# Flamingo cross-attention and expert layer on one core: value projection without padding columns, reciprocals widened by GpSimd, one eviction for one PSUM bank, mask loads ahead of gate broadcasts

## The diff under test

The value weight loses its zero columns: two products of 64 columns per step (in place of 256) write the values densely, and two VectorE operations of 64 partitions each add the bias and spread the heads into `vmain`, whose zero places are set once at the start. The widening of the reciprocals moves from a ScalarE copy to a GpSimd product with ones, behind the mask conversion in GpSimd's step. The two copies out of `bank_c` become one of 512 columns into `wT`, which takes over the places of `ct`. The gate broadcasts of steps 55 to 61 are issued right behind the mask load of their step, ahead of the prior and context loads, where they stood behind all loads of the step. Five of the first group's gate operations on VectorE come one step earlier. The layout of the input weights on the host follows.

```diff
--- before.py
+++ after.py
@@ -68,7 +68,8 @@
 EXP_MASK = 0x7F800000
 ROOT_SEED = 0x5F3759DF
 W0_COLS = 3 * P + 4 + 4
-W1_COLS = 4 * HALF * STRIP // 2 + HALF * STRIP + 5 * P
+VCOLS = HALF * DH
+W1_COLS = 3 * VCOLS + 5 * P
 
 
 
@@ -94,9 +95,9 @@
         w0, w1 = sb("w0", [P, W0_COLS]), sb("w1", [P, W1_COLS])
         ident, wq_sb, wk_sb = (w0[:, k * P:(k + 1) * P] for k in range(3))
         bias_q, bias_k, gates_in, headmask = (w0[:, 3 * P + f:3 * P + l] for f, l in ((0, 1), (1, 2), (2, 4), (4, 8)))
-        wv_st = w1[:, 0:2 * HALF * STRIP].rearrange("p (e c) -> p e c", e=2)
-        bv_st = w1[:, 2 * HALF * STRIP:3 * HALF * STRIP]
-        wv_sb, wo_sb, remmask, bv_rows, bo_rows = (w1[:, 3 * HALF * STRIP + k * P:3 * HALF * STRIP + (k + 1) * P] for k in range(5))
+        wv_main = w1[:, 0:2 * VCOLS].rearrange("p (e c) -> p e c", e=2)
+        bv_main = w1[:, 2 * VCOLS:3 * VCOLS]
+        wv_sb, wo_sb, remmask, bv_rows, bo_rows = (w1[:, 3 * VCOLS + k * P:3 * VCOLS + (k + 1) * P] for k in range(5))
         eyes = sb("eyes", [P, 4 * (KMAIN + KREM)], F16)
         maskeye, maskeye_rem = eyes[:, 0:4 * KMAIN], eyes[:, 4 * KMAIN:4 * (KMAIN + KREM)]
         late = sb("late", [P, P + EXPERTS])
@@ -136,7 +137,6 @@
         mask_in, mask16 = sb("mask_in", [P, 2, 2 * P], I32), sb("mask16", [P, 2, 2 * P], F16)
         xn = sb("xn", [P, 2, D])
 
-        ct = sb("ct", [P, 2, 2 * P])
         qT = sb("qT", [P, 2, P])
         kT = sb("kT", [P, 2, KWIDE])
         kblk = sb("kblk", [P, 2, 4, KEYS])
@@ -148,7 +148,8 @@
         negmax, sums = sb("negmax", [P, 2, H]), sb("sums", [P, 2, H])
         rsum = sb("rsum", [P, 2, H])
         wmain, wrem = sb("wmain", [P, HALF // 2, P]), sb("wrem", [P, 2, P])
-        wT = sb("wT", [P, 2, 10, P])
+        wT = sb("wT", [P, 2, 12, P])
+        xnT, rexpT = wT[:, :, 10, :], wT[:, :, 11, :]
         rexp = sb("rexp", [P, H, DH])
         oT = sb("oT", [P, P])
         xb = sb("xb", [P, 2, D])
@@ -274,10 +275,12 @@
 
                 sp.dma_start(probT[:, p, :], fsideT[bass.ds(u, 1)].rearrange("o k s -> (o k) s")).then_inc(gT_ld[p], 16)
 
-            def reload(k, p, slot, with_ctx=True):
+            def reload(k, p, slot, with_ctx=True, chunk=None):
 
                 sp.wait_ge(mask16_ready, k + 1)
                 load_mask(k + 2, p)
+                if chunk is not None:
+                    widen(0, 0, chunk)
                 sp.wait_ge(w_ready, k + 1)
                 load_g(k + 2, p)
                 if with_ctx:
@@ -339,9 +342,7 @@
             for k in range(OUT - 2, B - 2):
                 if k == OUT:
                     keep(0, 0)
-                reload(k, k % 2, k % RING4, with_ctx=k < B - RING4)
-                if k > OUT:
-                    widen(0, 0, k - OUT - 1)
+                reload(k, k % 2, k % RING4, with_ctx=k < B - RING4, chunk=k - OUT - 1 if k > OUT else None)
             widen(0, 0, BLOCKS // CUT - 1)
             spread(1, 1)
             with sp.Fori(0, GROUPS // 2 - 1) as k:
@@ -396,7 +397,7 @@
                     pe.wait_ge(ct_copied, u + 1)
                     pe.wait_ge(ctx_ld[slot], loads * 16)
                     o = ps[:, bank_d, :]
-                    pe.matmul(o[:, 0:P], wq_sb[:], ct[:, up, 0:P], start=True, stop=True)
+                    pe.matmul(o[:, 0:P], wq_sb[:], xnT[:, up, :], start=True, stop=True)
                     pe.matmul(o[:, P:P + KWIDE], wk_sb[:], ctxT[:, slot, 0:KWIDE], start=True, stop=True).then_inc(qk_done, 1)
 
                 def project_v(u, slot):
@@ -409,7 +410,7 @@
                               start=True, stop=True)
                     for e in range(2):
                         rows = slice(KMAIN * e, KMAIN * e + KMAIN)
-                        last = pe.matmul(ps[rows, bank_v, 0:HALF * STRIP], ctxT[:, slot, KREM:KREM + KMAIN], wv_st[:, e, :], start=True, stop=True)
+                        last = pe.matmul(ps[rows, bank_v, 0:VCOLS], ctxT[:, slot, KREM:KREM + KMAIN], wv_main[:, e, :], start=True, stop=True)
                     last.then_inc(v_done, 1)
 
                 def turn_d(u, up):
@@ -695,21 +696,17 @@
                                    bias=bias_qs[:, 0:1]).then_inc(q_ready, 1)
                 if batch(t + 2) or batch(t - 2):
                     act.wait_ge(ct_done, t + 3)
-                if batch(t - 2):
-                    after(act, oT_ready, t - 3)
-                    act.copy(wT[:, p, 8:10, :].rearrange("p c k -> p (c k)"), ps[:, bank_c, 0:2 * P])
                 if batch(t + 2) or batch(t - 2):
+                    if batch(t - 2):
+                        after(act, oT_ready, t - 3)
                     after(act, qk_done, min(t + 1, B) if isinstance(t, int) else t + 1)
-                    cols = slice(0 if batch(t + 2) else P, 2 * P if batch(t - 2) else P)
-                    act.copy(ct[:, p, cols], ps[:, bank_c, 2 * P + cols.start:2 * P + cols.stop]).then_inc(ct_copied, 1)
+                    cols = slice(0 if batch(t - 2) else 2, 4 if batch(t - 2) else 3)
+                    act.copy(wT[:, p, 8 + cols.start:8 + cols.stop, :].rearrange("p c k -> p (c k)"),
+                             ps[:, bank_c, cols.start * P:cols.stop * P]).then_inc(ct_copied, 1)
                 if batch(t):
                     after(act, rsum_ready, t - 1)
                     after(act, w_ready, t - 1)
                     exponentials(0)
-                if batch(t - 1):
-                    act.wait_ge(rsum_ready, t)
-                    after(act, ct_done, t + 3)
-                    act.copy(rexp[:], rsum[:, q, :, None].broadcast_to([P, H, DH])).then_inc(rexp_ready, 1)
                 first_group(t)
                 if batch(t):
                     exponentials(1).then_inc(exp_done[0], 1)
@@ -828,6 +825,7 @@
             dve.memset(zeros[:], 0.0).then_inc(zeros_ready, 1)
             dve.memset(wrem[:], 0.0).then_inc(zeroed, 1)
             dve.memset(ones[:], 1.0).then_inc(ones_ready, 1)
+            dve.memset(vmain[:], 0.0).then_inc(zeroed, 1)
             def token_stats(first, last):
 
                 for b in range(first, last):
@@ -999,7 +997,14 @@
                 if batch(t - 1):
                     dve.wait_ge(v_done, t)
                     after(dve, pv_done, t - 1)
-                    dve.tensor_tensor(vmain[:, q, :], ps[:, bank_v, 0:HALF * STRIP], bv_st[:], ALU.add).then_inc(vmain_ready, 1)
+                    if isinstance(t, int) and t == 1:
+                        dve.wait_ge(zeroed, 2)
+                    spots = lambda v: v.rearrange("p (g h d) -> p g h d", h=2, d=DH)
+                    for e in range(2):
+                        rows = slice(KMAIN * e, KMAIN * e + KMAIN)
+                        v = dve.tensor_tensor(free_dims(vmain[rows, q, DH * e:DH * e + 1], (2 * STRIP, HALF // 2), (STRIP + 2 * DH, 2), (1, DH)),
+                                              spots(ps[rows, bank_v, 0:VCOLS]), spots(bv_main[rows, :]), ALU.add)
+                    v.then_inc(vmain_ready, 1)
                     after(dve, vrem_ready, t - 2)
                     dve.tensor_tensor(vrem_m[:, q, :], ps[:, bank_v, HALF * STRIP:HALF * STRIP + P], remmask[:],
                                       ALU.mult).then_inc(vremm_ready, 1)
@@ -1007,7 +1012,7 @@
                     dve.wait_ge(pv_done, t - 1)
                     dve.wait_ge(ct_copied, t + 3)
                     after(dve, r_done, t - 2)
-                    dve.tensor_tensor(oT[:], ps[:, bank_v, HALF * STRIP + P:HALF * STRIP + 2 * P], ct[:, p, P:2 * P],
+                    dve.tensor_tensor(oT[:], ps[:, bank_v, HALF * STRIP + P:HALF * STRIP + 2 * P], rexpT[:, p, :],
                                       ALU.mult).then_inc(oT_ready, 1)
 
             def token_stats2(u):
@@ -1221,15 +1226,15 @@
                     token_stats(36 + t, 37 + t)
                 if t == GATED:
                     gates(0)
+                if t == GATED + 1:
+                    gates_top(0)
                 if t == GATED + 2:
-                    gates_top(0)
+                    gates_against(0)
                 if t == GATED + 3:
-                    gates_against(0)
+                    gates_more(0)
                 if t == GATED + 4:
-                    gates_more(0)
+                    gates_rank(0)
                 if t == GATED + 5:
-                    gates_rank(0)
-                if t == GATED + 6:
                     gates_kept(0)
 
             def early_stats(i, j):
@@ -1260,6 +1265,7 @@
         @block.gpsimd
         def _(pool):
             pool.wait_ge(zeroed, 1)
+            pool.wait_ge(ones_ready, 1)
             pool.wait_ge(first_w, 16)
 
             def step(t, p, used, slot, used4):
@@ -1297,6 +1303,11 @@
                 if batch(t + 1):
                     pool.tensor_scalar(mask16[:, q, :], mask_in[:, q, :], -1.0, MASK_SCALE,
                                        ALU.add, ALU.mult).then_inc(mask16_ready, 1)
+                if batch(t - 1):
+                    pool.wait_ge(rsum_ready, t)
```

(13 more changed lines are left out.)

## The program it belongs to

```python
def xattn(query, key_in, value, group_prob, mask, ...):
    q, k, v = heads(query @ wq_k + wq_b), heads(key_in @ wk_k + wk_b), heads(value @ wv_k + wv_b)
    logits = einsum('bhqd,bhkd->bhqk', q, k) / sqrt(dh) + (1.0 - mask)[:, None] * -1e9
    attn = softmax(logits) * group_prob[:, None]
    return merge(einsum('bhqk,bhkd->bhqd', attn, v)) @ wo_k + wo_b

def ffn(x, expert_sel, keys, values):
    gates = sigmoid(x @ expert_sel.T)              # 32 experts
    gate_full = keep_top_4(gates)
    scores = relu(einsum('nd,edf->nef', x, keys)) * gate_full[:, :, None]
    return einsum('nef,efv->nv', scores, values)

x = x + tanh(g_xattn) * xattn(layernorm(x), ctx, ctx, fside, mask, ...)
x = x + tanh(g_ffn) * ffn(layernorm(x), expert_sel, keys, values)
```

## Baseline

| | |
|---|---|
| median of 3 runs | 729.42 us |
| profiled execution | 730.08 us, span 728.3 us, granted TensorE clock 0.991 |
| attention stage | up to about 365 us; expert stage from there on |
| TensorE matmul busy | 696.3 us (96%), 5988 instructions |
| VectorE busy | 600.7 us (82%) |
| ScalarE busy | 539.1 us (74%) |
| GpSimd busy | 590.3 us (81%) |
| 120 to 180 us of the span (steady attention) | TensorE 58.67, VectorE 58.04, ScalarE 59.41, GpSimd 50.88 us of 60 |
| 330 to 360 us (end of attention) | TensorE 26.59, VectorE 25.64, ScalarE 27.99, GpSimd 23.18 us of 30 |

### Profiler output for the unedited kernel

How to read it: one execution, slowest core, us unless ns; L and a number is a source line. 1 busy time by engine, 2 the same in 40 slices (tenths; PEclk the granted TensorE clock), 3 DMA queues, 4 the chain that set the end, 5 groups by cost and what they waited for, 6 DMA issues and landing times.

```text
span 728.3 us, 21832 instructions
## 1 busy us (share of the span) xinstructions
PE 696.3 (96%) x5988; PEld 427.9 (59%) x5988; DVE 600.7 (82%) x1547; ACT 539.1 (74%) x1923; POOL 590.3 (81%) x881
## 2 busy tenths in 40 slices
PE   6898999999899999998899999999999999999997
PEld 4666777776677776776654444444444444444443
DVE  7999999998899999998878889876677776677653
ACT  5698999999899999999946555555555555655553
POOL 2668988889988988987768887887888888888885
PEclk8899999999999999999999999999999999999999
DMA  9422222222222222226607888988888988888983
GB/s 346 160 63 52 69 67 73 58 73 58 61 69 65 68 66 60 68 78 167 153 3 164 189 201 191 241 207 197 201 200 196 241 207 186 202 200 205 232 204 89
DMA packets 69704, 102.44 MB, mean 141 GB/s; under 512 B 16897, under 2 KB 52097, under 8 KB 69121
## 3 DMA queue, kind: packets, MB, share of 16 engines
q1 hardware_dynamic: 68624, 96.99, 55.0%
q10 hardware_dynamic: 1008, 4.59, 1.6%
HBM read 96.31 MB, written 5.24 MB: 139 GB/s over the span
## 4 chain that ended last, share of the span: by engine, by line
PE 58%; ACT 19%; DVE 9%; issue 7%; POOL 3%; DMA 3%; ACTq 1%; SPq 0%; POOLq 0%; DVEq 0%
ACT soft L673 11%; PE ps L572 7%; PE ps L574 7%; PE ps L573 7%; PE ps L588 7%; PE ps L590 7%; PE ps L589 7%; ACT xn L686 2%; DMA mask_in<-in_mask 2%; PE ps L456 2%; PE ps L379 2%; PE ps L435 1%; DVE negmax L976 1%; ACT qT L694 1%; ACT kT L691 1%
## 5 line engine op out<-in xcount | busy, mean ns | idle before, releaser
L1324 POOL TENSOR_TENSOR hid_lo<-hid,hid_hi 128x512 f16<-128x512 f32 x256 | 293.0, 1160 | 59.6 <-ACT hid_hi L772 48.1
L772 ACT CAST hid_hi<-hid 128x512 f16<-128x512 f32 x256 | 156.6, 617 | 152.1 <-DVE hid L1117 151.9
L1117 DVE SCALAR_TENSOR_TENSOR hid<-ps,gates_wide 128x512 f32<-128x512 f32 x256 | 175.9, 688 | 90.3 <-PE ps L574 64.6
L673 ACT ACTIVATE soft<-ps,negmax 128x77 f32<-128x77 f32 x512 | 170.2, 410 | 15.7 <-DVE negmax L959 15.5
L673 ACT ACTIVATION_READ_ACCUMULATOR soft<-ps,negmax 128x1 f32 x512 | 139.5, 290 | 0.0
L1273 POOL TENSOR_TENSOR wmain<-soft,prob_g 128x512 f32<-128x512 f32 x64 | 76.1, 1189 | 36.9 <-ACT soft L673 35.3
L572 PE MATMUL ps<-x_hi,keys_hi 128*128 128x512 f16 x256 | 97.0, 379 | 0.9 <-DVE x_all L971 0.9
L588 PE MATMUL ps<-hid_hi,values_hi 128*128 128x512 f16 x256 | 97.0, 379 | 0.2 <-POOL hid_lo L1324 0.2
L589 PE MATMUL ps<-hid_hi,values_lo 128*128 128x512 f16 x256 | 97.0, 379 | 0.0
L590 PE MATMUL ps<-hid_lo,values_hi 128*128 128x512 f16 x256 | 97.0, 379 | 0.0
L574 PE MATMUL ps<-x_hi,keys_lo 128*128 128x512 f16 x256 | 97.0, 379 | 0.0
(11 more groups left out here) (188 smaller groups left out, 1525.4 us busy)
## 6 DMA issues: line engine op xcount, KB each, us to landing
gates_wide<-gates_dram SPq DMA_DIRECT2D x256, 256.0 KB, 7.2
mask_in<-in_mask SPq DMA_DIRECT2D x64, 128.0 KB, 2.2
ctxT<-in_ctx SPq DMA_DIRECT2D x64, 102.5 KB, 2.0
probT<-in_fsideT SPq DMA_DIRECT2D x64, 64.0 KB, 2.0
out<-keys_raw SPq DMA_DIRECT2D x16, 256.0 KB, 7.9
prob_g<-in_fside SPq DMA_DIRECT2D x64, 38.5 KB, 1.8
x_all<-in_x SPq DMA_DIRECT2D x1, 1280.0 KB, 15.7
keys_raw<-in_keys ACTq DMA_DIRECT2D x1, 1024.0 KB, 11.0
```

The costliest lines, as they stand in the source:

```text
L673: v = act.activation(soft[:, p, h * KEYS:(h + 1) * KEYS], ps[:, bank_lg[r], (h - 4 * r) * KEYS:(h - 4 * r + 1) * KEYS], ACT.Exp, bias=negm ...
L772: act.copy(hid_hi[:, f % RING, :], hid[:, f % LAG, :]).then_inc(hhi_ready, 1)
L1117: dve.scalar_tensor_tensor(hid[:, f % LAG, :], ps[:, bank_u[f % UP], :], 0.0, gates_wide[:, f, :], ALU.max, ALU.mult).then_inc(hid_ready, 1)
L1324: pool.tensor_tensor(hid_lo[:, f % RING, :], hid[:, f % LAG, :], hid_hi[:, f % RING, :], ALU.subtract).then_inc(hlo_ready, 1)
```

## Measured

The edit hardly moved the run time (-0.37%).

The changed kernel took a median of 727.15 us (725.42 to 728.51, 8 runs) against 729.84 us (728.91 to 730.49, 8 runs) on the same chip: a ratio of 0.9963, 95% interval 0.9951 to 0.9976. That is 2.7 us, where 10 to 11 were forecast. The profiled execution took 727.01 us, span 725.2 us.

The account below looks back on a forecast made before the run. ScalarE alone was taken to bound the steady attention step, 5.16 us, with TensorE as full. Steady steps 9, first steps 1, normalization about -1 and the end 3 made 11 to 12 us, less about 1 for coupling: 719 us (713.5 to 726).

Parts of the forecast that it names:

- steady steps: Attention stage: about 42 steps, each 0.22 us shorter as ScalarE's step falls from 5.16 to about 4.92 us; 9 us.
- first steps: First twelve attention steps, full of VectorE's statistics: claimed to give 1 us.
- normalization: The few attention steps with GpSimd's normalization, where its added product won't fit: claimed to take about 1 us back.
- end of attention: Last attention steps: masks ahead of broadcasts and shorter value products cut GpSimd's mask waits; 3 us, less if priors come late.
- The two savings named: ScalarE's step: the widening copy goes, 0.19 us, and two copies become one, counted as 0.05 us.
- VectorE trades one addition for two shorter ones, about even: VectorE's attention step: one addition is replaced by two shorter ones, claimed to cost about the same.
- TensorE gets back about half of its value products, which it needs: TensorE's attention step: value products of 0.65 us shrink by about 0.3 us; TensorE is as full as ScalarE.
- The priors behind the broadcasts: End of attention: late priors stall the last steps, part of a slower case with GpSimd binding, 733 us; slower 0.09.

## Afterwards

### Why the prediction was wrong

The direction was right and the size was not: 10 to 11 us were forecast (719 us, 713.5 to 726), and the change gave 2.7 us (727.15 against 729.84, ratio 0.9963, 0.9951 to 0.9976).

**The main cause.** The measured gain is that of one part, the mask loads ahead of the gate broadcasts. Put alone into the kernel before, it took the time from 729.47 to 725.77 us (ratio 0.9952, 0.9937 to 0.9967). With all other parts of the change but the broadcasts back behind the loads, the kernel took 733.6 us where the one before took 730.22 (1.005, 1.0033 to 1.0067). The other parts do shorten some steps, but they give it back in others, because two of them load another engine that is nearly full in those steps: the spreading of the values VectorE, the widening of the reciprocals GpSimd. Each step of the pipeline lasts as long as the fullest engine needs in that very step, and which one that is changes along the stage.

Term by term, forecast and measured (profiled executions): steady steps 9 and 2.5 us, first steps 1 and -0.1, normalization -1 and -3.9, end of attention 3 and 4.5. The measured terms add up to 3.0 us, near the 2.7 between the medians. The largest gap is in the steady steps.

**"Forty-two steady steps win 0.22 us each", 9 us in all.** This was the step that failed. The reading of the chain was right where it was taken: before, it ran through ScalarE alone, 5.16 us a step, and the change left ScalarE and TensorE at about 4.95. That is what steps 33 to 42 took, mostly with TensorE in the chain (215 to 250 us). (The two savings named, 0.19 and 0.05 us, make 0.24 and not the 0.22 that the sum used; 0.21 were measured.) But the 42 steps, 12 to 53, are not all alike. The undisturbed ones, 32 to 42, won 2.0 us, those with the first gates, 43 to 53, won 0.6, and steps 12 to 28 lost 0.1: 2.5 us in all.

In steps 12 to 27 VectorE also runs two statistics operations, 0.20 us from start to start each. Before, VectorE's step fitted under ScalarE's 5.16 us (VectorE, start us, us, line, operation):

```profile
120.46 0.41 DVE L1002 TENSOR_TENSOR vmain<-ps,w 128x256 f32<-128x256 f32 x1
120.79 0.28 DVE L1004 TENSOR_TENSOR vrem_m<-ps,w 128x128 f32<-128x128 f32 x1
...
121.58 0.78 DVE L951 TENSOR_REDUCE sums<-soft 128x8 f32<-128x616 f32 x1
122.40 0.86 DVE L959 TENSOR_REDUCE negmax<-ps 128x4 f32<-128x308 f32 x2
```

From the start of its sums to the start of the next reduction 0.82 us passed, where 0.69 are enough after the change, which leaves 0.13 us of room:

```profile
119.86 0.78 DVE L949 TENSOR_REDUCE sums<-soft 128x8 f32<-128x616 f32 x1
120.55 0.85 DVE L957 TENSOR_REDUCE negmax<-ps 128x4 f32<-128x308 f32 x2
```

The spreads then cost 0.15 us more than the addition, and 5.16 - 0.13 + 0.15 make the 5.18 measured. After, that room is gone and the chain of waits runs through VectorE, here from the spreading pair to the next step's sums (start us, us, engine and line):

```profile
123.76 0.21 DVE vmain L1005
...
123.98 0.23 DVE vmain L1005
...
124.24 0.29 DVE vrem_m L1009
124.53 0.20 DVE oT L1015
124.73 0.20 DVE bn_all L1021
124.93 0.19 DVE bn_all L836
125.12 0.33 DVE sums L949
```

These 16 steps took 5.18 us each, 0.02 more than before, where 3.5 us in all had been counted on. With the widening back on ScalarE they still took 5.18, so GpSimd's new product is not what holds them.

**"VectorE trades one addition for two shorter ones, about even."** Mis-sized. One addition of 128 partitions by 256 columns had started 0.33 us before the next operation. The two of 64 partitions by 64 columns take 0.48 us together, though they handle a quarter of the columns each. With a single spreading operation of all 128 partitions (which leaves out the placing of the odd heads' values) the next operation started 0.13 us later, steps 18 to 27 fell from 5.18 to 4.96 us, and the whole took 721.46 us (ratio to before 0.9876, 0.986 to 0.9893). That time lies inside the forecast range: without the price of the pair the change would have come out there.

**"GpSimd's normalization takes about 1 us back."** Mis-sized too: it took 3.9. Steps 9 to 11 went from 15.65 to 18.42 us and steps 29 to 31 from 19.10 to 20.18. With the widening of the reciprocals put back on ScalarE they took 15.97 and 18.99, and the whole was the same, 726.79 us: what the move saves in the undisturbed steps (5.08 there with ScalarE, 4.95 with GpSimd) is lost here. The forecast had taken GpSimd's mean idle time before the weighting product, 0.63 us a step, and set one 0.46 us product against it. It had said that this would not fit where GpSimd normalizes, and that was right: between 74 and 90 us of the kernel before, GpSimd was busy 14.92 of 16 us. But the loss in steps 9 to 11, 2.8 us, is more than three products of 0.41 us add up to, and what makes up the rest was not traced.

**"The first twelve steps give 1 us."** They gave nothing: leaving out steps 9 to 11, which are counted above, steps 0 to 8 went from 57.40 to 57.51 us. With the single spreading operation they took 56.57, so that the pair weighs there as well, by one execution of each.

**"TensorE gets back about half of its value products, which it needs."** Right: 0.65 to 0.33 us a step. With the padded projection back the steps 33 to 42 took 5.11 us in the mean, TensorE's own pace, and the whole 730.18 us, no faster than before (1.0, 0.999 to 1.0011).

**"The end of attention gives 3 us."** Right in kind, low in size: steps 54 to 62 went from 48.75 to 44.29 us. The mask order alone gives 3.0 of these 4.5 us. Mask loads landed 3.8 us after their issue before and 2.2 after (medians of 315 to 355 us), and GpSimd's waits for masks after 310 us fell from 9.6 to 1.4 us. The priors behind the broadcasts, the way in which the end had been feared to become slower, did come later, 3.6 us after their issue and not 1.9, but nothing waited for them. In these steps the mask order is worth more in the changed kernel (4.7 us) than in the one before (3.0). With the broadcasts in front of the masks again TensorE waited 4.7 us in 3 times for the reciprocals that GpSimd now makes behind the mask conversion; that this is the reason was not tried by itself.

**Left open.** Steps 43 to 53 won 0.6 us where eleven undisturbed steps won 2.0. Steps 49 and 51 grew from 5.15 and 5.21 to 6.35 and 6.41 us. They stayed long (6.41 and 6.19) with the widening back on ScalarE, so it is not that. How the loss falls on single steps varies: steps 49 to 52 together took 22.20 us before and 23.74 after, and 23.89 with the broadcasts back, where steps 49 and 51 were short and 50 and 52 long. With the mask order alone, and so without the earlier gate operations on VectorE, they took 22.68, and with all parts but a single spread 22.98; the earlier gate operations were not tried by themselves. The merging of the two copies was not undone by itself either.

### What to carry to other kernels

When all engines of a software pipeline are nearly full, a chain read in one window tells which engine binds in those steps and no others: write down each engine's work for every kind of step (with statistics, with normalization, with broadcasts), and take the largest sum of each kind. Idle time averaged over steps is no room for new work; look for the steps in which there is hardly any. When small loads and large ones share a queue, look at what is issued right in front of the load that an engine waits for: 3.7 us came here from one change of order. And price an operation by the distance to the next start, with its partitions and neighbours as they will be: splitting one operation into two on other partitions cost more here than three quarters of the columns saved.

### What the runs showed of the hardware

The two VectorE operations on different halves of the partitions did not overlap their neighbours as others do. The two spreads, each 0.22 us long, started 0.22 us apart, and the next operation, back on partition 0, another 0.26 us later; the same operation on all 128 partitions, also 0.22 us long, let the next start after 0.13 us. This agrees with the Trainium skill, "VectorE: DVE Perf Modes", section "Two Vector instructions with no wait between them": an instruction whose input starts in another group of 32 partitions than the input last read from the same memory, or whose output starts in another group than the last output into the same memory, starts only when every earlier Vector instruction has finished.

TensorE's granted clock fell to 0.50, the 1.2 GHz level, after TensorE had stood 1.67 us for GpSimd in step 8 to 9 of the changed kernel, and step 9 took 8.04 us. In three variants with the same GpSimd work (padded values back, broadcasts back behind the loads, one spreading operation) the clock stayed at 1.00 there, and the steps 9 to 11 took the same time together (18.42 us with the fall; 18.42, 18.47 and 18.48 without). In steps 29 to 31 the clock fell in the changed kernel (0.50 from 182 to 184 us; the three steps took 20.18 us) and with one spreading operation (0.56 in the mean of 178 to 180 us; 20.61), and stayed at 1.00 in the other two variants (20.29 and 20.21). So the lower clock changed how the loss is spread over the three steps, and their sum by at most 0.4 us: GpSimd, which was busy for nearly all of these stretches, set the pace.
